# A decoder layer on one core: V's projection moved to the Mamba stage, K and q stored in DRAM in the scores' order

**Trace summary.** The page is one execution under the profiler, slowest core; times in us unless marked ns, Lnnn a source line. Parts: engine busy times, 40 slices in busy tenths (PEclk is TensorE's granted clock), DMA queues, the critical chain, the costliest instruction groups (busy, mean ns, idle before and its releaser), DMA issues. The chain is left out here.

```text
span 1190.0 us, 19339 instructions
## 1 busy us (share of the span) xinstructions
PE 981.0 (82%) x5792; PEld 673.6 (57%) x5793; DVE 771.4 (65%) x1632; ACT 542.6 (46%) x1402; POOL 524.3 (44%) x337
## 2 busy tenths in 40 slices
PE   6677668787887877789998999899772999999987
PEld 2333334343433433446666666666552999999975
DVE  4487989897999788357777788687754222222215
ACT  3447534853675354246555566455530332222222
POOL 0568886899789998000000000045044333333420
PEclk9599898988988988978888899799765999999997
DMA  3800353234204400679878989969916111111114
GB/s 100 283 5 14 111 194 108 68 138 142 83 16 193 121 0 28 112 146 180 141 160 153 156 165 170 161 124 215 230 28 212 32 35 35 35 35 35 35 37 161
DMA packets 103957, 130.99 MB, mean 110 GB/s; under 512 B 32408, under 2 KB 95276, under 8 KB 103772
## 3 DMA queue, kind: packets, MB, share of 16 engines
q1 hardware_dynamic: 94828, 118.22, 42.3%
q0 software_dynamic: 3584, 7.51, 2.0%
q10 hardware_dynamic: 5488, 4.57, 1.2%
HBM read 94.74 MB, written 35.52 MB: 109 GB/s over the span
## 5 line engine op out<-in xcount | busy, mean ns | idle before, releaser
L1099 PE MATMUL y_ps<-hb,ident 128*128 128x400 f32 x512 | 223.8, 574 | 109.4 <-POOL hb L723 99.2
L715 POOL TENSOR_TENSOR hb<-w,Bs 128x1600 f32<-128x1600 f32 x64 | 230.0, 3595 | 45.6 <-DVE w L995 41.5
L1099 PEld LDWEIGHTS y_ps<-hb,ident 128*128 128x128 f32 x512 | 102.3, 213 | 219.7 <-POOL hb L723 135.9
L841 ACT ACTIVATE dA<-w,decay 128x400 f32<-128x400 f32 x256 | 141.9, 587 | 156.8 <-DVE hb L971 107.7
L1461 ACT ACTIVATE w<-w,nmx 100x361 f32<-100x361 f32 x256 | 150.7, 590 | 118.3 <-DVE nmx L1550 118.3
L1537 DVE CUSTOM_DVE_ANT_0 w<-s_ps,early 100x361 f32<-100x361 f32 x256 | 126.3, 530 | 46.1 <-PE s_ps L1692 42.5
L723 POOL TENSOR_TENSOR hb<-hb,Cs 128x800 f32<-128x800 f32 x64 | 127.1, 1986 | 62.2 <-DVE hb L963 62.0
L2025 ACT ACTIVATE hT<-hT_ps,b1c 128x128 f32<-128x128 f32 x256 | 69.5, 382 | 174.5 <-PE hT_ps L2168 174.5
L1416 POOL COPY early<-inv 100x256 f32<-100x256 f32 x16 | 6.4, 400 | 296.1 <-DVE inv L1558 296.1
L2168 PEld LDWEIGHTS hT_ps<-xTt,early 128*128 128x128 f32 x1024 | 120.6, 194 | 3.5 <-issue 1.9
L2168 PE MATMUL hT_ps<-xTt,early 128*128 128x128 f32 x1024 | 121.1, 277 | 1.3 <-DVE xTt L2091 1.3
(11 more groups left out here) (282 smaller groups left out, 1400.4 us busy)
## 6 DMA issues: line engine op xcount, KB each, us to landing
k<-k_parts SPq DMA_DIRECT2D x128, 180.5 KB, 7.4
Bs<-bc_rows SPq DMA_DIRECT2D x16, 800.0 KB, 4.7
Cs<-bc_rows SPq DMA_DIRECT2D x16, 800.0 KB, 6.5
k_parts<-k_sb SPq DMA_DIRECT2D x64, 180.5 KB, 5.9
w<-in_L_ffn_W SPq DMA_DIRECT2D x16, 512.0 KB, 11.8
xe<-zeros SPq DMA_DIRECT2D x8, 935.2 KB
q<-q_parts SPq DMA_DIRECT2D x128, 50.0 KB, 2.6
early<-in_ctxT SPq DMA_DIRECT2D x16, 361.0 KB, 3.9
```

Source lines behind the costliest of these rows:

```text
L715: pool.tensor_tensor(hb[:, V % HB_RING:V % HB_RING + 2], du[:, q % 2, half(gp)].unsqueeze(1).to_broadcast(shape), Bs[:, n:n + 2].unsqueeze ...
L841: ins = act.activation(dA[V % 2][:, i * QT:(i + 1) * QT], delta[:, q % 2, g], ACT.Exp, scale=decay[:, g, n:n + 1])
L1099: ins = pe.matmul(y_ps[i][:, 0:QT], ident[:], hb[:, V % HB_RING, i], start=False, stop=(n == STATES - 1))
```

**Timings so far.**

| | before |
|---|---|
| median of 3 runs | 1184.64 us |
| profiled execution: time, span | 1192.02 us, 1190.0 us |
| TensorE busy | 981.0 us (82%) |
| VectorE busy | 771.4 us (65%) |
| ScalarE busy | 542.6 us (46%) |
| POOL busy | 524.3 us (44%) |
| HBM read, written | 94.74 MB, 35.52 MB |

**Task.**

```python
x = layernorm(x + mamba(x))                       # 16 sequences x 100 steps x 256
# cross-attention, 16 heads of depth 16, 361 keys
qh = split_heads(x @ wq + bq)
kh = split_heads(ctx @ wk + bk)                   # ctx: 16 x 361 x 256
vh = split_heads(ctx @ wv + bv)
attn = softmax(qh @ kh.T / 4 + mask * -1e9)
x = layernorm(x + (attn @ vh) @ wo + bo)
x = layernorm(x + moe(x))                         # 8 experts, top 2, width 1024
```

**Patch.** V of all sequences is projected in 48 chunks of up to 128 keys within stage A, 11 chunks in each of the first three quads and 15 in the last. ScalarE copies each from PSUM, and it is stored to `v_rows` in DRAM. In stage B each sequence loads its V into `v_in`, and POOL adds the bias while it writes the padded layout; TensorE's projection and VectorE's additions there go away. `q_rows` and `k_rows` hold each part twice, in the order of the scores' partitions: eight stores of K a sequence where there were four, and one load of K and one of q where there were eight each. Each `q_rows` quad takes eight stores of half the size where it took two. The clearing of `xe` moves between the spreads of B and C, and some semaphores are merged.

```diff
+V_AT = (2, 9, 11, 14, 25, 26, 27, 28, 29, 30, 31)
+V_AT_LAST = (0, 1, 2, 3, 4, 9, 10, 11, 12, 13, 14, 17, 18, 21, 22)
...
+    for q in range(QUADS):
+        for at in V_AT_LAST if q == QUADS - 1 else V_AT:
+            put(q, at, "v", q, chunk)
+            chunk += 1
...
 # stage A, SyncE
+            def load_chunk(i):
+                b, (at, rows) = i // len(KCH), KCH[i % len(KCH)]
+                sp.dma_start(ctx_in[:, i % 2, :, 0:rows], dram["ctxT"][b].rearrange("(c p) t -> p c t", p=P)[:, :, at:at + rows]
+                             ).then_inc(chunk_loaded[i % 2], 16)
+            def values_of(q, units):
...
+                            uses.wait_freed(sp, task)
+                            sp.dma_start(v_rows[b, k:k + rows], v_sb[0:rows, i % 2]).then_inc(v_stored[i % 2], 16)
+                            if i + 2 < SEQS * len(KCH):
+                                load_chunk(i + 2)
...
+                values_of(q, range(0, 10))
                 store_bc(q + 1)
-                if q:
-                    end.store_q(sp, q - 1)
-                for k in range(CHUNKS):
-                    spread_bc(q + 1, k)
...
+                values_of(q, range(10, 19))
+                for k in range(CHUNKS):
+                    spread_bc(q + 1, k)
+                    if q and k == 0:
+                        end.store_q(sp, q - 1)
+                    if q < 2:
+                        e = EXPERTS // 2 * q + k
+                        clear(xe[e * SPAN + TOKENS:e * SPAN + TOKENS + CLEARED], CLEAR_P)
+                    first_unit = STATES + (k + 1) * PER - 1
+                    values_of(q, range(first_unit, first_unit + PER))
 # stage A, ScalarE
+            def copy_chunk(task):
+                i = task[2]
+                rows = KCH[i % len(KCH)][1]
+                wait_full(act, task)
+                if i >= 2:
+                    act.wait_ge(v_stored[i % 2], 16 * (i // 2))
+                free_bank(act.copy(v_sb[0:rows, i % 2], bank_of(task)[0:rows, 0:D]), task)
 # stage A, TensorE
+                elif name == "v":
+                    i = task[2]
+                    rows = KCH[i % len(KCH)][1]
...
+                    pe.wait_ge(chunk_loaded[i % 2], 16 * (i // 2 + 1))
+                    for c in range(DC):
+                        ins = pe.matmul(bank[0:rows, 0:D], ctx_in[:, i % 2, c, 0:rows], wv[:, c],
+                                        start=(c == 0), stop=(c == DC - 1))
 # stage B, SyncE
             def load_q(seq, s, b):
...
-                for u in range(2):
-                    for m, part in enumerate((0, 0, 1, 1)):
-                        at = u * PARTS * HD + m * HD
-                        sp.dma_start(q4[at:at + HD, s].bitcast(F32),
-                                     q_parts[part, u * P:(u + 1) * P, bass.ds(b * STEPS, STEPS)]
-                                     .rearrange("(t r) n -> r t n", r=HD)).then_inc(q_loaded[s], 16)
+                rows = q_rows.rearrange("u m r t n -> (u m r) t n")
+                sp.dma_start(q4[:, s].bitcast(F32), rows[:, :, bass.ds(b * STEPS, STEPS)]).then_inc(q_loaded[s], 16)
             def store_k(seq, s, name, o, before):
...
-                for part in range(2):
-                    sp.dma_start(k_parts[s, part, o * P:(o + 1) * P], k_sb[:, part, o].bitcast(F32)).then_inc(k_stored, 16)
+                for again in range(2):
+                    for part in range(2):
+                        sp.dma_start(k_rows[s, o, 2 * again + part].rearrange("r t k -> t r k"),
+                                     k_sb[:, part, o].bitcast(F32)).then_inc(k_stored, 16)
             def load_k(s, stored):
                 sp.wait_ge(k_stored, stored)
-                for u in range(2):
-                    for m, part in enumerate((0, 1, 0, 1)):
-                        at = u * PARTS * HD + m * HD
-                        sp.dma_start(k4[at:at + HD, s, :, 0:KEYS].bitcast(F32),
-                                     k_parts[s, part, u * P:(u + 1) * P].rearrange("(t r) k -> r t k", r=HD)
-                                     ).then_inc(k_loaded[s], 16)
+                sp.dma_start(k4[:, s].bitcast(F32), k_rows[s].rearrange("u m r t k -> (u m r) t k")
+                             ).then_inc(k_loaded[s], 16)
...
                 if seq.makes(1):
                     load_q(seq, 1 - s, seq.count(1, 1))
                     load_k(1 - s, seq.count(STORES, 2 * STORES))
+                    alone(sp)
+                    wait(sp, v_ready, seq.count(len(KCH)))
+                    load_v(seq.count(1, 1), 1 - s)
 # stage B, POOL
+            def pad_v(seq, s, loaded):
+                wait(pool, pv_done, seq.count(SPS))
...
+                wait(pool, v_loaded[s], loaded)
+                heads = dict(m=PAIRS, i=PAIR // HD)
+                for n, (_, rows) in enumerate(KCH):
+                    pool.tensor_tensor(v[0:rows, s, n, :, 0::2], v_in[0:rows, s, n].rearrange("p (m i r) -> p m i r", **heads),
+                                       bv[0:rows].rearrange("p (m i r) -> p m i r", **heads), ALU.add).then_inc(v_ready, 1)
 # stage B, VectorE: copy_v and its three calls a sequence
-                seq.free(dve.tensor_tensor(v[0:rows, s, n, :, 0::2],
-                                           seq.bank(name)[0:rows, 0:D].rearrange("p (m i r) -> p m i r", **heads),
-                                           bv[0:rows].rearrange("p (m i r) -> p m i r", **heads), ALU.add), name)
 # stage B, TensorE: values and its three calls a sequence
-                for c in range(DC):
-                    ins = pe.matmul(bank[0:rows, 0:D], ctxT[:, s, c, at:at + rows], wv[:, c],
-                                    start=(c == 0), stop=(c == DC - 1))
...
+                    if j == 2:
+                        pe.wait_ge(v_ready, seq.count(len(KCH), len(KCH)))
```

More of the change, by code:

```diff
@@ L164, with __init__ @@
 EARLY = DC * 2 * INNER + 2 * DC * QT + G * QT
+Q_STORES = DC * 2 * 2 * 16
 class QuadEnd:
-    def __init__(self, pr, ctx, tag, first, shared, x1, x1T, q_sb, q_parts, q_stored, ident, eps, uses):
+    def __init__(self, pr, ctx, tag, first, shared, x1, x1T, q_sb, q_rows, q_stored, ident, eps, uses):
         self.first, self.x1, self.x1T, self.q_sb, self.ident, self.eps, self.uses = (
@@ L272, in store_q @@
             self.uses.wait_freed(sp, ("q", q, o))
-        for part in range(2):
-            sp.dma_start(self.q_parts[part, :, q * QT:(q + 1) * QT].rearrange("(c p) t -> p c t", p=P),
-                         self.q_sb[:, part].bitcast(F32)).then_inc(self.q_stored, 16)
+        for o in range(DC):
+            for again in range(2):
+                for part in range(2):
+                    rows = self.q_rows[o, again if part == 0 else 2 + again][:, :, q * QT:(q + 1) * QT]
+                    sp.dma_start(rows.rearrange("r t n -> t r n"), self.q_sb[:, part, o].bitcast(F32)
+                                 ).then_inc(self.q_stored, 16)
 class Uses:
@@ L476, in dispatch, with stage_a @@
         self.send(pool, s)
-def stage_a(pr, x1, shared, q_parts, q_stored, bc_rows, ident, xe, y_rows, cleared, wb_loaded, ctx_loaded):
+def stage_a(pr, x1, shared, q_rows, q_stored, v_rows, bc_rows, ident, xe, y_rows, cleared, wb_loaded, ctx_loaded):
     nc, dram = pr.nc, pr.dram
@@ L502, in stage_a @@
         q_sb = sb("q_sb", [P, 2, DC, QT], F32R)
-        zeros = sb("zeros", [P, ROW])
+        zeros = shared.zeros
         logs = sb("logs", [P, HALF, QT])
@@ L544, in stage_a @@
         first_full, first_free = sem("first_full"), [sem(f"first_free{i}") for i in range(6)]
-        q_scaled = sem("q_scaled")
+        chunk_loaded, v_stored = ([sem(f"{name}{i}") for i in range(2)] for name in ("chunk_loaded", "v_stored"))
         ring = hb[0:LORA].rearrange("p r g t -> p (r g t)")
@@ L609, in wait_freed @@
             of(task).wait_freed(eng, task)
-        end = QuadEnd(pr, ctx, "quad", 0, shared, x1, x1T, q_sb, q_parts, q_stored, ident, eps, uses)
+        end = QuadEnd(pr, ctx, "quad", 0, shared, x1, x1T, q_sb, q_rows, q_stored, ident, eps, uses)
         block = ctx.enter_context(nc.Block())
@@ L647, in spread_bc @@
                              ).then_inc(bc_loaded[k], 16)
+            def load_chunk(i):
[3 more added lines that the diff above has]
+            def values_of(q, units):
+                for at in units:
+                    for task in slots.get((q, at), ()):
+                        if task[0] == "v":
+                            i = task[2]
+                            b, (k, rows) = i // len(KCH), KCH[i % len(KCH)]
+                            uses.wait_freed(sp, task)
+                            sp.dma_start(v_rows[b, k:k + rows], v_sb[0:rows, i % 2]).then_inc(v_stored[i % 2], 16)
+                            if i + 2 < SEQS * len(KCH):
+                                load_chunk(i + 2)
             load_xT(0)
@@ L654, in _ @@
                 spread_bc(0, k)
-            sp.dma_start(x1[:], dram["x"].rearrange("s t d -> t s d")).then_inc(x_loaded, 16)
```

(62 more changed lines are left out.)

105 lines of the change are left out of this document (48 added, 57 removed).

**Outcome.** New time over old: 1.058, so slower.

The changed kernel takes 1260.49 us (median of 4 runs, 1254.5 to 1269.92) against 1187.38 us before: 1.058 times as long, 95% interval 1.0531 to 1.0629. The profiled executions span 1190.0 and 1260.5 us.

A forecast was written before the change was run, and what follows sets the result against it. The prediction took TensorE to set the pace in cross-attention. From 1184.6 us it took 37 for the freed projection and added 4 for K and the lead and 5 for the Mamba stage: 1156.6, predicted as 1157 us, range 1136 to 1190.

The forecast's parts named there:

- the gaps can hold it: Mamba stage: 50 us of projection on TensorE fits into 480 us in which it is busy 364.7; 5 us counted as loss.
- loads of V's context queue behind the spreading of B and C: Mamba stage: context loads wait behind these spreads; together with the shared small banks counted at 5 us.
- gain of 37 us in cross-attention: Cross-attention: without V's projection each of 16 sequences loses 2.3 us rather than 3.1, as TensorE sets the pace.
- waits on K and the lead: Cross-attention: 4 us in all taken off the gain for waits on K and for the longer lead.
- the doubled K stores make DMA the limit: Cross-attention, strongest opposite case: with V's load, a sequence takes 24.5 us, not 23.1; kernel 1215 us; slower by over 2% 0.12.

**Why the prediction was wrong.**

The prediction was 1157 us, range 1136 to 1190, with 0.55 on faster; measured were 1260.49 us, slower by 5.8%.

**The main cause is the waits for the chunks' transfers in the Mamba stage: 60 of 70.5 us.** V's projection was cut into 48 chunks there, and each needs its context loaded and its result stored. The prediction allowed 5 us for this, since "the gaps can hold it". The engines' time was indeed there: with all the projection's matmuls and copies kept and only the chunk loads and the waits for loads and stores taken away, the stage's last product on POOL started at 475.9 us, against 475.0 before the change and 534.8 with it, and the kernel took 1200.7 us (one run). What failed is the step from idle time to a free ride. TensorE takes its tasks in order, and it waited 54.4 us in all, up to 17.9 us at once, for the context of a chunk; ScalarE, VectorE and POOL followed. Idle time elsewhere in the stage, 119 us of TensorE, didn't help.

**The largest part of these 60 us comes from clears that stand ahead of the chunks on SyncE.** SyncE issues the chunks' stores and context loads in one line with four clears of 935.2 KB in each of the first two quads of sequences, which the change moved between the spreads of B and C. Behind a clear the issue of a 128 KB store takes up to 12.9 us, and the load that follows it waits. The first two quads lost 20.0 and 25.4 us; the third, with as many chunks at the same units and the same spreads but no clears, lost 3.9 us. The last quad lost 11.4 us without any clear: there the transfers for cross-attention keep SyncE for 14 us ahead of the chunks. The prediction had named the line ("loads of V's context queue behind the spreading of B and C") and counted 5 us for it and the shared banks together. It overlooked the clears, though the trace before showed SyncE held for 43.81 us by five of them, four of 935.2 KB and one of 129 KB, at a place where nobody waited.

No cure tried by itself gave back much more than a third of this. With the clears issued after each quad's chunks the kernel took 1240.7 us, with the chunk transfers on ScalarE's own queue 1239.9 us, with the chunks three units apart 1243.6 us: 17 to 21 us each. In the first the clears stood ahead of the next quad's chunks, and the third quad then lost 14.4 us instead of 3.9. In the second the landings grew, and ScalarE spent 42 us on issuing. In the third a chunk's store still stood behind each of the eight clears. No run had the clears out of this stage altogether, so what that would give back is an inference from the quads and was not timed.

The Trainium skill, in DMA: Bandwidth & Descriptors, section Issuing engines are not separate DMA queues, says that transfers started by different engines run on the same 16 DMA engines and interleave, and that another issuer saves only the issue time, usually a small one. This case agrees in the first half: on ScalarE's queue the chunks' loads had a median landing of 4.9 us where the shortest takes 2.2. The issue time was not small here: up to 12.9 us on SyncE for the store of a chunk, at most 0.61 us for such a store on ScalarE's queue.

**Of the gain of 37 us in cross-attention about a third, at most, was there.** The prediction took TensorE, busy 88.7 of 100 us, for the pace, and turned 3.1 us of removed work a sequence into 2.3 us of time. With V's projection and additions simply left out of the kernel before, it took 1186.94 us against 1189.2, a ratio of 1.000 (0.9954 to 1.0046); the profiled execution of that kernel shows 6 us of gain over fifteen sequences, and the changed kernel with V's load issued first 10 us. Two things in the rows show why. First, the pace at full clock. These two sequences of the kernel before stand side by side (span, busy us of PE, PEld, DVE, ACT and POOL, granted clock, DMA share, GB/s),

```profile
626.40:650.30 23.90, 22.16 (x196) 15.25 (x194) 17.38 (x57) 13.13 (x42) 1.07 (x2) 0.86 0.85 153
650.30:670.60 20.30, 18.39 (x195) 13.14 (x194) 17.17 (x57) 13.02 (x42) 1.08 (x2) 1.00 0.92 160
```

these two are of the changed one,

```profile
706.10:728.10 22.00, 20.75 (x180) 14.44 (x177) 15.99 (x54) 13.02 (x42) 3.21 (x6) 0.73 0.66 210
...
751.50:771.10 19.60, 16.32 (x182) 11.17 (x181) 16.58 (x55) 12.92 (x42) 3.19 (x5) 1.00 0.73 234
```

and this is one of the kernel before without V's work:

```profile
623.10:642.30 19.20, 16.43 (x186) 11.44 (x185) 16.09 (x55) 12.90 (x42) 1.09 (x2) 1.00 1.05 173
```

At full clock the work taken off TensorE is worth some 2 us of its time, from 18.4 to 18.8 us down to 16.3 to 16.5, and not 3.1. A sequence then takes 19.4 to 19.6 us in the changed kernel, and 19.2 us with V's work simply left out, where it took 20.3 to 20.8 us: half of the freed time is gained, or somewhat more. The rest becomes idle time of TensorE; that the chain of scores, maxima and exponentials sets this pace is likely, but no run shortened the chain alone. Second, the clock. Of nine sequences four ran at full clock throughout before the change, three after it and two in the kernel without V's work; the others have stretches at 1.2 GHz and take 21.5 to 24.1 us, but for one of 19.1 us at 0.95 granted. On average over the nine 0.90 was granted before, 0.83 and 0.84 with less work on TensorE. The 88.7 busy us were not a measure of need, for a part of them was the same work at the low clock: 22.2 us busy at 0.86 granted, 18.4 us at full clock. The Trainium skill, in TensorE: Matmul & The Clock Gate, section What's actually happening, calls the low rate the default that activity releases. This trace agrees as far as it goes: with less work on TensorE the granted clock was lower, in the changed kernel and in the kernel without V's work alike.

**V's way back cost the last six sequences 14 us.** The prediction counted 4 us for waits on K and the lead. POOL waited for V instead, up to 11.9 us, ahead of its dispatches to the experts, and so handed TensorE the reciprocals of the softmax sums late. With V's load issued first in each sequence the last six took 146.2 us instead of 163.0. The fear that the doubled K stores make DMA the limit wasn't borne out: the DMA share fell from 0.90 to 0.68 over nine sequences though the rate rose from 161 to 217 GB/s. The 5 us more between the stages stay open. They need not be the chunks' doing, for the same stretch, 60.0 us before, took 64.3 us in the profiled execution of the kernel before without V's work.

**What to carry to other kernels.**

Idle time of an in-order engine can take work in only if the data for each piece is there in time: before moving work into a stage, list what else its transfers stand in line with, and how long the longest of those holds the issuing engine. An issuer that is held costs nothing until somebody waits for what it issues next. A busy share near 90% at a granted clock under 1 doesn't show that the engine sets the pace; compare repetitions at full clock, or leave the work out once and time it, before paying for its removal elsewhere. When one wait is cured and only a third comes back, look where the same transfer has gone.

**What the runs showed of the hardware.**

- An issue on SyncE isn't a constant cost. Usually it took 0.35 to 0.5 us; right behind clears of 935.2 KB, in rows of 1,032 bytes, 6 to 14 us, and four clears with the next load held SyncE from 173.8 to 219.4 us. With the same clears in SyncE's queue, 94 issues on ScalarE's own queue took at most 1.73 us each: what was held is the engine whose queue has the clears.
- K and q stored in the scores' order, with V's rows added, moved more bytes in less DMA time: over nine sequences the DMA share fell from 0.90 to 0.68 while the rate rose by a third. One load of K of 1448 KB in long rows lands in 6.6 us where eight of 180.5 KB took 7.4 us each. No run had this layout alone.
- Removing 3.1 us of 23.1 from TensorE in every sequence (some 2 us where it ran at full clock) changed the kernel's time by nothing that could be measured, at a granted clock of 0.84 instead of 0.90.
